# A graph layer over edges: prep tiles of 16 edges a partition, and another order of ScalarE's copies

## The edit

A prep tile holds 16 edges a partition, 2048 edges or 512 blocks; there are 49, in a ring of three. One prep step runs every second turn of the loop: loads, stores, `part1`, `part3` and `rest1` in even turns, `part2` and `rest2` in odd ones. The store of a prep tile is 576 KB instead of 288 KB, and it waits for 16 gathers. On GpSimd the gathers of prep tile 0 are done in two halves around the gathers of the set-up, and those of prep tiles 1, 2, ... follow the entries. On ScalarE two things change places: `copy_parts` stands ahead of `exponents`, and the first `copy_sums` of a turn ahead of `row_places`.

```diff
-PREP_EDGES = 8
+PREP_EDGES = 16
+PREP_BLOCKS = PREP_EDGES // SLOTS
-PREP_RING = 5
-PREP_FIRST = 4
-LEAD = PREP_FIRST + 4
+PREP_RING = 3
...
             store_prep(0)
-            store_prep(1)
...
             for t in range(FIRST, LAST + 1):
-                q = t + LEAD
-                load_prep(q + 1)
+                if t % 2 == 0:
+                    load_prep(t // 2 + 5)
                 if t + 4 > 1:
                     load_records(t + 4)
...
                 load_mask(t + 2)
-                store_prep(q - 2)
+                if t % 2 == 0:
+                    store_prep(t // 2 + 3)
                 if t + 3 > 0:
                     load_flags(t + 3)
...
-            gather_features(0)
+            gather_features(0, 0, PREP_EDGES // 2)
...
-            gather_features(1)
+            gather_features(0, PREP_EDGES // 2, PREP_EDGES)
...
-            for q in range(2, PREP_FIRST):
-                gather_features(q)
-            for q in range(PREP_FIRST, PREPS):
+            for q in range(1, PREPS):
                 gather_features(q)
...
             for t in range(FIRST, LAST + 1):
-                q = t + LEAD
+                copy_parts(t + 2)
                 exponents(t - 1)
-                copy_parts(t + 2)
-                part1(q)
+                if t % 2 == 0:
+                    part1(t // 2 + 4)
                 copy_features(t + 2)
                 copy_forward(t)
+                copy_sums(t - 2, 0)
                 row_places(t)
-                copy_sums(t - 2, 0)
                 copy_maxima(t)
                 end_places(t + 1)
                 select(t + 3)
-                part2(q - 1)
-                part3(q - 2)
+                if t % 2 == 0:
+                    part3(t // 2 + 3)
+                else:
+                    part2(t // 2 + 4)
                 copy_sums(t - 2, 1)
...
                 shift(t)
-                rest1(q)
-                rest2(q - 1)
+                if t % 2 == 0:
+                    rest1(t // 2 + 4)
+                else:
+                    rest2(t // 2 + 4)
```

More of the change, by code:

```diff
@@ L161, in gnn_kernel @@
         in_rest = sb("in_rest", [P, PREP_RING, PREP_EDGES, FEAT])
-        split = sb("split", [P, PREP_RING, 2, WORDS], I32)
+        split = sb("split", [P, PREP_RING, PREP_BLOCKS, WORDS], I32)
         split16 = split[:, :, :, 0:H_AT].bitcast(BF16)
@@ L389, in store_prep @@
                 sp.wait_ge(h_landed[u], PREP_EDGES * rounds(q, PREP_RING))
-                sp.dma_start(split_d[2 * q * P:2 * (q * P + n), :].rearrange("(p b) w -> p (b w)", b=2),
+                sp.dma_start(split_d[PREP_BLOCKS * q * P:PREP_BLOCKS * (q * P + n), :].rearrange(
+                                 "(p b) w -> p (b w)", b=PREP_BLOCKS),
                              split[0:n, u, :, :].rearrange("p b w -> p (b w)")).then_inc(split_stored[u], 16)
@@ L433, in load_records @@
                 v, w = t % RING, t % 2
-                q = min(t, PREPS - 1)
+                q = min(t // 2, PREPS - 1)
                 sp.wait_ge(base_copied, 1)
@@ L538, in gather, with gather_features @@
                 return nc.gpsimd.indirect_dma_start(out, None, src, bass.IndirectOffsetOnAxis(idx, 0))
-            def gather_features(q):
+            def gather_features(q, lo=0, hi=PREP_EDGES):
                 if not prep(q):
@@ L544, in gather_features @@
                 pool.wait_ge(in_landed[u], 32 * (q // PREP_RING + 1))
-                for e in range(PREP_EDGES):
+                for e in range(lo, hi):
                     at = H_AT + H_WORDS * (e % SLOTS)
@@ L617, in part3 @@
                                in_rest[0:n, u, :, :].unsqueeze(2)).then_inc(in_part3, 1)
-            for q in range(PREP_FIRST):
-                part1(q)
-                part2(q - 1)
-                part3(q - 2)
+            part1(0)
+            part1(1)
+            part2(0)
+            part2(1)
+            part3(0)
             def row_places(t):
@@ L927, in rest1 @@
                 first = split16[0:n, u, :, :].rearrange("p b (s k) -> p b s k", s=SLOTS)[:, :, :, 0:FEAT]
-                V.tensor_tensor(in_rest[0:n, u, :, :].rearrange("p (b s) k -> p b s k", b=2),
-                                edge_feat[0:n, u, :].rearrange("p (b s k) -> p b s k", b=2, s=SLOTS), first,
+                V.tensor_tensor(in_rest[0:n, u, :, :].rearrange("p (b s) k -> p b s k", b=PREP_BLOCKS),
+                                edge_feat[0:n, u, :].rearrange("p (b s k) -> p b s k", b=PREP_BLOCKS, s=SLOTS), first,
                                 ALU.subtract).then_inc(in_rest1, 1)
@@ L937, in rest2 @@
                 second = split16[0:n, u, :, :].rearrange("p b (s k) -> p b s k", s=SLOTS)[:, :, :, 48:48 + FEAT]
-                r = in_rest[0:n, u, :, :].rearrange("p (b s) k -> p b s k", b=2)
+                r = in_rest[0:n, u, :, :].rearrange("p (b s) k -> p b s k", b=PREP_BLOCKS)
                 V.tensor_tensor(r, r, second, ALU.subtract).then_inc(in_rest2, 1)
@@ L979, in _ @@
             V.tensor_copy(w_part[:, 2, :], w_rest[:, :]).then_inc(w_split, 1)
-            for q in range(PREP_FIRST - 1):
-                rest1(q)
-                rest2(q - 1)
+            rest1(0)
+            rest1(1)
+            rest2(0)
             for j in range(COLS):
@@ L1020, in _ @@
             link(V.memset(tile_ends[:, :], 0.0))
-            rest1(PREP_FIRST - 1)
-            rest2(PREP_FIRST - 2)
+            rest2(1)
             v_eng.wait_ge(table_landed, 16)
```

5 lines of the change are left out of this document (removed).

## The computation

```python
w_m = (efeat @ W_msg + b_msg).reshape(E, in_f, -1)
w_a = (efeat @ W_attn + b_attn).reshape(E, in_f, -1)
h_src = feat[src][:, :, None]
e1, e2 = w_m * h_src, w_a * h_src
seg_max = segment_max(e2, dst)
ex = exp(e2 - seg_max[dst])
attn = ex / segment_sum(ex, dst)[dst]
ft = segment_sum(e1 * attn, dst)
x = layernorm(x + ft.sum(axis=1))
```

## Where the time went without the edit

| | |
|---|---|
| median of 3 runs | 1625.65 us (1624.0 to 1627.71) |
| the profiled execution's own time | 1624.55 us |
| its span | 1622.8 us |
| busy: TensorE matmul / VectorE / ScalarE / GpSimd | 80% / 92% / 63% / 60% |
| mean granted TensorE clock | 0.976 |

### Its profile

How to read it: one execution, slowest core, us unless ns; L and a number is a source line. 1 busy time by engine, 2 the same in 40 slices (tenths; PEclk the granted TensorE clock), 3 DMA queues, 4 the chain that set the end, 5 groups by cost and what they waited for, 6 DMA issues and landing times. The chain is left out here.

```text
span 1622.8 us, 20981 instructions
## 1 busy us (share of the span) xinstructions
PE 1305.2 (80%) x5657; PEld 673.7 (42%) x5657; DVE 1492.2 (92%) x1519; ACT 1021.2 (63%) x2091; POOL 971.9 (60%) x878
## 2 busy tenths in 40 slices
PE   0004899999999999999999999999999999999930
PEld 0002444444444444444444444444444444444420
DVE  7616999999999999999999999999999999999858
ACT  1003676777677776777677777777677766666445
POOL 5777777777677777776777777777777200000064
PEclk9999899999999999999999999999999999999965
DMA  4314444444444444444444444444444432222152
GB/s 109 89 19 118 106 132 127 122 124 132 122 125 116 124 131 124 122 124 130 123 125 116 130 127 127 118 124 131 124 122 120 119 98 88 82 82 85 53 144 76
DMA packets 175997, 182.89 MB, mean 113 GB/s; under 512 B 48245, under 2 KB 131546, under 8 KB 175881
## 3 DMA queue, kind: packets, MB, share of 16 engines
q1 hardware_dynamic: 142217, 159.14, 31.2%
q0 software_dynamic: 33664, 22.42, 9.7%
HBM read 92.56 MB, written 88.73 MB: 112 GB/s over the span
## 5 line engine op out<-in xcount | busy, mean ns | idle before, releaser
L538 POOL DMA_INDIRECT split<-x_parts,edge_src x784 | 873.9, 1115 | 325.8 <-issue 221.2
L868 PE MATMUL bank_sum<-em,row_onehot 128*128 128x512 f32 x1744 | 853.7, 602 | 28.8 <-ACT sum_rows L710 28.8
L1106 DVE TENSOR_TENSOR em<-bank_prod,h_rows 128x1024 f32<-128x1024 f32 x440 | 515.3, 1212 | 39.6 <-issue 33.1
L868 PEld LDWEIGHTS bank_sum<-em,row_onehot 128*128 128x128 f32 x1744 | 304.1, 189 | 262.4 <-issue 229.7
L1124 DVE TENSOR_TENSOR em<-em 128x1024 f32<-128x1024 f32 x220 | 267.3, 1216 | 3.5 <-ACT em L669 3.5
L856 PE MATMUL bank_prod<-w_rows,partsT 100*128 100x512 bf16 x880 | 267.8, 386 | 1.6 <-DVE em L1106 1.5
L1149 DVE TENSOR_TENSOR em<-em,bank_max 128x2048 f32<-128x2048 f32 x110 | 250.5, 2277 | 2.2 <-ACT node_max L701 2.2
L710 ACT COPY sum_rows<-bank_sum 128x512 f32<-128x512 f32 x218 | 125.7, 576 | 167.1 <-PE bank_sum L868 167.1
L693 ACT COPY chunk_fwd<-bank_max 128x512 f32<-128x512 f32 x110 | 64.5, 586 | 237.2 <-PE bank_max L798 237.2
L669 ACT ACTIVATE em<-em 128x2048 f32<-128x2048 f32 x110 | 210.4, 1913 | 1.8 <-DVE em L1149 1.7
L538 POOL DMA_INDIRECT rec<-sums,rec_from_i x4 | 4.0, 1000 | 277.5 <-DMA sums<-sum_rows 276.6
(11 more groups left out here) (194 smaller groups left out, 1241.5 us busy)
## 6 DMA issues: line engine op xcount, KB each, us to landing
sums<-sum_rows SPq DMA_DIRECT2D x110, 512.0 KB, 3.0
rec<-split_records SPq DMA_DIRECT2D x220, 144.0 KB, 2.2
split_records<-split SPq DMA_DIRECT2D x97, 288.0 KB
mask<-tile_table SPq DMA_DIRECT2D x110, 192.0 KB, 3.3
split<-x_parts,edge_src POOLq DMA_INDIRECT x784
rel<-tile_table SPq DMA_DIRECT2D x110, 64.0 KB, 2.9
edge_feat<-in_features SPq DMA_DIRECT2D x97, 64.0 KB
flag<-tile_table SPq DMA_DIRECT2D x110, 2.0 KB
```

What stands on the lines that cost most here:

```text
L538: return nc.gpsimd.indirect_dma_start(out, None, src, bass.IndirectOffsetOnAxis(idx, 0))
L868: mm = nc.tensor.matmul(sums_bank(t, g)[:, :], row_onehot[:, t % RING, g, :], em[:, t % RING, s * GROUPS + g, :, :, :].rearrange("p i m o ...
L1106: V.tensor_tensor(em[:, v, 2 * j:2 * j + 2, :, :, :].rearrange("p s i m o -> p s i (m o)"), bank_prod[j % 2][:, :, :].rearrange("p s (i x) ...
```

## Measured

The edit saved 1.8% of the run time.

The changed kernel takes 1596.06 us (median of 4 runs, 1595.14 to 1598.72) against 1625.18 us before (4 runs, 1624.0 to 1627.71): ratio 0.9821, 95% interval 0.9804 to 0.9838. Forecast were 1590 us and a range of 1580 to 1606. The profiled execution took 1596.14 us, its span is 1594.4 us, its mean granted clock 0.963.

What follows compares the result with a forecast made beforehand. A closed loop over TensorE and ScalarE, not VectorE, was taken as the bound. 1624.55 + 7.6 (start) - 33.9 (prep turns) - 8.9 (late turns) = 1589.4, with 1.1 us for the median 1590 us; range 1580 to 1606.

Steps and rivals of the forecast that it cites:

- The closed loop: TensorE's sums, ScalarE's copies and exponential, TensorE's features bound each turn without VectorE; opening it saves 0.39 us a tile.
- the second rival: VectorE is the bound already: only 6.6 us go, the start costs 7.6, 1626 us, no difference; chance 0.06.
- The late turns: Tiles without prep: 12.1 us taken between VectorE's 11.85 and TensorE's 12.38, saving 0.47 us each, 8.9 us for 19.
- The start: Start of the loop: flags of tile 1 come 5.6 us later, two turns on 2 more; 7.6 us lost.
- The flags behind the 48th gather: Two turns after the first delay: flags used at 174.1; VectorE taken to have 2 us of 3 in hand.
- SyncE issues half as many loads and stores, likewise [covered]: Prep on SyncE: fewer loads and stores, off the loop and covered by idle time; no cost in the sum.
- The first rival: Flags late in even turns behind the 576 KB store: the 0.32 us gap stays, 14 us, 1604 us; chance 0.14.
- 11.2 us in a turn of 12.2, which still fits: GpSimd: eight gathers a tile at 1.40 us each take 11.2 us and fit the new turn.
- Exponential: ScalarE's exponential, moved behind the parts, ends at S + 4.39, `weigh` starts at S + 5.89: 1.5 us left.
- 98 x 0.07: Second rival's only gain: shorter prep on VectorE saves 0.07 us a tile, given as 6.6 us.
- the lower end of 1581: Forecast's own fast end: start costs 4 us and late tiles take 11.85 us.

Runs made afterwards that it cites:

- the order alone: Kernel before with only the two ScalarE swaps (parts ahead of the exponential, first copy of sums ahead of the row matrices), prep tiles of 8 edges: 1585.56 us, ratio 0.9752.
- the prep tiles alone: Changed kernel with both ScalarE swaps undone, leaving the prep tiles of 16 edges: 1641.26 us, ratio 1.0099.
- the sums alone: Kernel before with only the first copy of the sums moved ahead of the row matrices on ScalarE: 1590.63 us, ratio 0.9788.

## Afterwards

### Why the prediction was right, and where not

- **The closed loop, and what opens it: right.** 12.18 us a turn in even and odd turns, as forecast, 0.39 saved. The order alone gives 12.25, VectorE's list without gap; the prep tiles alone give 12.57. VectorE was not the bound before, and the second rival is out.
- **The late turns: mis-sized.** Taken were 12.1; measured 11.84, the lower end. TensorE's bound of 12.38 subtracted idle times as the profile shows them; by starts, one of the two waits was 0.41 instead of 0.25. With 88 turns with prep and 18 without, where the forecast had 87 and 19, the turns gave 4.7 us more than forecast.
- **The start: right.** First multiplication 6.2 us later (5.6 forecast), the shift of tile 2 8.4 later (7.6). The flags behind the 48th gather are used at 174.22 (174.1 forecast), and VectorE waits 2.08 us for them (2 forecast).
- **What the sum had no term for: the last prep tile.** "SyncE issues half as many loads and stores, likewise [covered]" was the step that failed: one of those stores has 106 rows, and cost 10.9 us. The first rival had the mechanism, flags behind a slow store, but put it into every second turn; there TensorE does not wait.
- **GpSimd: mis-sized.** "11.2 us in a turn of 12.2, which still fits" took the mean gather of a 12.57 us turn. In the shorter turn one gather can take 4.34 us, GpSimd then does seven a turn instead of eight, and a store comes late now and then. In the profiled execution that cost 1.6 us at 924.74.
- **Exponential: right.** 1.9 us ahead of `weigh` (1.5 forecast).

Balance against the profiled execution: 1589.4 forecast, + 0.8 at the start, + 0.3 in the third turn, + 1.6 late store, + 10.9 last store, - 4.7 late turns, - 1.3 because the 106 turns before held that much beyond 12.57 us each, - 0.6 behind the last of these turns. That gives 1596.4; it took 1596.14. The total came within 7 us of the forecast because a loss of 10.9 us that the sum did not have was met by 6.6 us of gains that it did not have either: that is luck. Two slips in the working change nothing: 98 x 0.07 is 6.9 and not 6.6, and the lower end of 1581 leaves out the 1.1 us that the forecast adds.

Open: which stalls the executions without a trace had. Why the split of the last store did not lower the median, and why two kernels spread over 12 and 18 us, is put down to held gathers because every turn over 13 us that a trace shows in the middle of a run with 12.18 or 12.25 us turns, the one with 106 rows aside, follows a stretch of them (16.01 us at 653.61 in the order alone, 17.03 at 835.74 in the sums alone). That is argued, not shown for the other executions, and why some gathers are held so long is open.

### What to carry to other kernels

Read what a wait of a pipelined engine costs from the distance of two starts with and without it. When a tile size changes, look at the row count of the last tile, not only at the number of tiles. When a turn is shortened, ask of every engine that "still fits" not what its mean instruction takes now, but which instructions of other engines can hold it in the new rhythm.

### What was not expected of the hardware

- A store of 106 rows (477 KB) went two rows at a time and kept small transfers behind it waiting for 11 us; 96 rows beside 32 did not.
- A gather of 0.94 us can take 4.34 when it starts 8.7 or 8.8 us after a shift, and 20 turns in a row can fall into that rhythm; others that start there take 1.5.
- TensorE's clock fell in the long wait and made it dearer. The changed kernel's stretches before, in and after the wait of 8.19 us (length, busy time and count of PE, PEld, DVE, ACT, POOL, then PEclk, DMA share, GB/s):

```profile
1260.00:1266.00 6.00, 6.00 (x29) 3.37 (x29) 6.00 (x7) 4.21 (x9) 0.41 (x1) 1.00 0.54 100
1272.00:1280.00 8.00, 0.19 (x1) 0.00 (x0) 2.13 (x2) 1.59 (x1) 0.00 (x0) 0.73 0.51 166
1280.00:1285.00 5.00, 4.62 (x13) 2.12 (x14) 3.03 (x3) 0.27 (x1) 0.00 (x0) 0.50 0.07 24
```

Granted were 1.00 ahead of it and 0.50 (1.2 of 2.4 GHz) in the 5 us behind it. There four summing instructions take 3.62 us (at 1281.72) instead of 1.88 (at 796.36), the maxima come late, and the shift waits 2.11 us more: a wait of 8.19 us cost 10.9.

- The same shows in two late stores. TensorE waited 2.27 us for `partsT` in the changed kernel's turn at 924.74 and 2.48 us in the turn at 1120.43 with the last store split, but the first lost 1.6 us and the second 4.9. The 6 us behind either wait:

```profile
932.00:938.00 6.00, 6.00 (x28) 3.34 (x28) 5.16 (x5) 3.00 (x9) 4.84 (x4) 1.00 0.62 164
...
1128.00:1134.00 6.00, 6.00 (x18) 3.12 (x18) 4.67 (x5) 0.67 (x2) 4.78 (x5) 0.50 0.51 123
```

The granted clock stayed at 1.00 in the first and was 0.50 in the second.
